# Second attention, even heads: masking scores on GpSimd and summing on ScalarE in place of a selection on VectorE

## The chip, the core and the metric

The program runs on one core of a Trainium2 chip. A core has TensorE (PE in the profile), VectorE (DVE), ScalarE (ACT), GpSimd (POOL) and SyncE (SP), which here issues the DMAs. The engines run side by side and meet through semaphores only. The metric is the device time of one execution in microseconds.

## What is computed

A small vision tower on 16 images of 256 x 256 values: a Haar wavelet stage, then layer 0 (causal attention with 16 heads of 16, a gated feed-forward part with SiLU), then layer 1 (attention with 16 heads of 64, relative positions and top-k, then a mixture of experts). The part that the change touches is layer 1's attention:

```python
scores = jnp.einsum('bhid,bhjd->bhij', q, k) * SCALE
scores = scores + jnp.einsum('bhid,ijd->bhij', q, rel_k)
top_vals = jax.lax.top_k(scores, TOPK)[0]          # TOPK = 64 of 256
threshold = top_vals[..., -1:]
scores = jnp.where(scores < threshold, -jnp.inf, scores)
attn = jax.nn.softmax(scores, axis=-1)
for i in range(ORDER):                             # ORDER = 3
    a_v = jnp.einsum('bhij,bhjd->bhid', attn, v_curr)
    if i == 0:
        a_v = a_v + jnp.einsum('bhij,ijd->bhid', attn, rel_v)
    v_curr = a_v
    res = res + alphas[i][None, :, None, None] * v_curr
```

So of each row of 256 scores the 64 largest are kept, the others count as nothing, and the kept ones are turned into weights with sum 1.

## The kernel before

After the wavelet stage the images are worked off in turns. One turn holds three images at once: `nxt` in layer 0, `now` in the scores and exponentials of layer 1's attention, `old` in the projection and gating behind it. At a turn's end all engines meet (`turn_end`; SP clears the semaphores and lets them go, L739). 16 turns have a `now`.

A turn goes over the 16 heads h of `now`; each head has four points, 4h to 4h+3, where a slice of the work of `nxt` and `old` is put in. A head's scores are 256 x 256, held as two tiles of 128 x 256 (t = 0, 1). What happens to head h:

- PE multiplies q and k of a pair of heads (`front`, in odd iterations) and ScalarE copies the two heads' scores out of PSUM (`scores_leave`, L1200). SP has read the relative terms back from DRAM (`rel_read`); GpSimd adds them (`rel_add`, L798, one 128x512 instruction a head). Scores of heads h+1 and h+2 are made in odd head h.
- VectorE (`threshold`) finds the 64th largest of each row in eight rounds: MAX8 gives the eight largest, MATCH_REPLACE strikes them out. Round 0 reads `scores` (L1524), the later ones `work` (L1527, L1535). After rounds 1, 3, 5 and 7 comes a point. The limit is the last value of round 7.
- GpSimd negates the row maximum (`negate`, L778), and ScalarE takes the exponentials of all scores (`exp1`, L1320) while VectorE is still in its rounds.
- VectorE (`select`) multiplies the exponentials by "score >= limit" and sums them (L1545, one SCALAR_TENSOR_TENSOR for each tile), and inverts the sums (L1553).
- GpSimd scales the weights by the inverted sums (`scale`, L811). SP writes them to DRAM and reads a skewed band back (`att_write`, `att_read`), PE transposes them (`probs_over`, `band_over`) and multiplies with v three times (`order`), ScalarE copying between (`avT_leave`, `av_leave`). This work on a pair of heads 2g and 2g+1 is done in the iterations 2g+2 and 2g+3.

Layer 0's attention, at the points, has the same shape without the limit: VectorE's maximum (L1454), ScalarE's exponential with sum (L1209), VectorE's reciprocal (L1462), GpSimd's scaling (`scale0`, L803).

Every engine's order is written out by hand in these loops; nothing is scheduled later. `scores` and `probs1` have four slots, `top`, `nmax1` and `sum1` two.

## Time and profile before

| | |
|---|---|
| median of 3 runs | 4043.5 us (4039.9 to 4043.84) |
| the profiled execution | 4046.14 us, span 4044.4 us |
| busy share of the span | PE 73%, DVE 89%, ACT 46%, POOL 35% |
| granted TensorE clock, mean | 0.842 of full |

The span runs from the first to the last instruction. The page's line of slices shows VectorE at nine tenths or more from the fourth of 40 slices to the 37th; ahead of that lies the wavelet stage, behind it the mixture of experts, which waits for its weights by DMA. A timeline row gives start and duration in microseconds, the engine, the line of the kernel, the operation and what it writes and reads; "x2" means two merged instructions, and what stands in brackets is idle time before it and what ended it. Durations of neighbours overlap a little, since an instruction starts while the one before it drains, so the step from start to start is the price of one.

### The profile page before, as it was taken

The page shows a single profiled execution, that of the slowest core. Times are in us where ns is not written, and L with a number is a line of the kernel's source. Part 1 is how long each engine was busy: PE and PEld are TensorE (multiplying, and loading weights), DVE is VectorE, ACT ScalarE, POOL GpSimd, SP SyncE. Part 2 cuts the span into 40 slices and gives each one's busy share as a digit, 9 for nine tenths or more (in the row PEclk, how much of TensorE's full clock was granted, in tenths as well). Part 3 has the DMA queues.
Part 4 walks back from the last instruction along what each step waited for, and adds up shares of the span by engine and source line. Part 5 has one row for each costly group of instructions (what it writes and reads, how often), then busy time and mean ns, then how long its engine had stood idle before and what let it go on. Part 6 is the DMA issues. An engine that isn't in the chain of part 4 may idle for free. (4 is left out here: it accounts for less than half of the span.)

```text
span 4044.4 us, 65690 instructions
## 1 busy us (share of the span) xinstructions
PE 2937.5 (73%) x17976; PEld 1942.3 (48%) x17976; DVE 3609.0 (89%) x14848; ACT 1878.9 (46%) x5687; POOL 1411.6 (35%) x2517
## 2 busy tenths in 40 slices
PE   0477777778777878777877877787777777765455
PEld 0244555555555555555555555455555555543222
DVE  7529999999999999999999999999999999999212
ACT  0235555555545555555555554555555555543100
POOL 0114333443434343434344343434343434433001
PEclk9867888888888888888888888898888888887677
DMA  6012322222222222222222222222222222222499
GB/s 202 26 36 69 96 77 86 72 88 87 78 83 83 91 70 91 77 89 76 87 72 88 87 81 81 83 92 70 92 79 87 75 86 82 80 86 87 145 384 317
DMA packets 362022, 396.17 MB, mean 98 GB/s; under 512 B 88851, under 2 KB 350518, under 8 KB 359734
## 3 DMA queue, kind: packets, MB, share of 16 engines
q1 hardware_dynamic: 357046, 387.78, 29.7%
q10 hardware_dynamic: 4608, 4.20, 0.3%
q8 instruction: 144, 2.36, 0.2%
q14 instruction: 224, 1.84, 0.2%
HBM read 202.62 MB, written 189.27 MB: 97 GB/s over the span
## 5 line engine op out<-in xcount | busy, mean ns | idle before, releaser
L1527 DVE MAX8 top<-work 128x8 f32<-128x256 f32 x3584 | 1329.5, 412 | 0.6
L1535 DVE MATCH_REPLACE8 work<-top,work 128x256 f32<-128x256 f32 x3072 | 1232.5, 408 | 0.0
L811 POOL TENSOR_SCALAR probs<-probs,rsum 128x256 f32<-128x256 f32 x512 | 239.7, 482 | 792.0 <-DVE rsum L1553 756.7
L798 POOL TENSOR_TENSOR scores<-scores,rel_in 128x512 f32<-128x512 f32 x256 | 323.1, 1283 | 521.6 <-ACT scores L1200 440.5
L1320 ACT ACTIVATE probs<-scores,nmax 128x256 f32<-128x256 f32 x512 | 231.8, 501 | 416.8 <-POOL nmax L778 416.2
L803 POOL TENSOR_SCALAR probs<-probs,rsum 128x128 f32<-128x128 f32 (+1 forms) x512 | 220.9, 451 | 481.5 <-DVE rsum L1462 481.4
L1200 ACT ACTIVATE probsT<-bank 128x384 f32<-128x384 f32 (+1 forms) x512 | 276.9, 545 | 202.2 <-PE bank L922 119.5
L1130 PE MATMUL bank<-probsT,av 128*64 128x256 f32 x2048 | 298.9, 416 | 91.2 <-ACT av L1200 87.8
L1085 PE MATMUL bank<-xnT,wqk 128*128 128x256 f32 x1024 | 327.5, 477 | 50.6 <-ACT xnT L1200 50.6
L1209 ACT ACTIVATE probs<-probs,nmax 128x128 f32<-128x128 f32 (+1 forms) x512 | 228.9, 455 | 135.6 <-DVE nmax L1454 135.6
L1545 DVE SCALAR_TENSOR_TENSOR probs<-scores,top,probs 128x256 f32<-128x256 f32 x512 | 269.0, 562 | 21.8 <-DVE top L1527 0.5
L1085 PEld LDWEIGHTS bank<-xnT,wqk 128*128 128x128 f32 x1024 | 239.6, 245 | 100.2 <-issue 54.9
L922 PE MATMUL bank<-ident,probs 128*128 128x128 f32 x768 | 163.6, 331 | 159.8 <-ACT yT L1238 151.9
L1097 PE MATMUL bank<-ident,probs 128*128 128x128 f32 x1024 | 182.6, 308 | 94.8 <-POOL probs L811 49.1
L1112 PE MATMUL bank<-ident,band 128*128 128x128 f32 x512 | 97.2, 322 | 197.4 <-issue 166.8
L1535 DVE MATCH_VALUE_LOAD work<-top,work 128x8 f32 x3072 | 235.2, 77 | 0.0
L1130 PEld LDWEIGHTS bank<-probsT,av 128*64 128x64 f32 x2048 | 131.4, 144 | 215.0 <-ACT av L1200 130.6
L787 POOL TENSOR_TENSOR lowT<-probsT,upper 128x256 f32<-128x256 f32 (+1 forms) x256 | 148.7, 603 | 218.1 <-ACT probsT L1200 217.7
L1524 DVE MAX8 top<-scores 128x8 f32<-128x256 f32 x512 | 191.8, 416 | 31.7 <-SPq L739 31.2
L1097 PEld LDWEIGHTS bank<-ident,probs 128*128 128x128 f32 x1024 | 138.3, 158 | 152.5 <-issue 80.2
L1535 DVE MATCH_REPLACE8 work<-top,scores 128x256 f32<-128x256 f32 x512 | 205.4, 409 | 0.0
L922 PEld LDWEIGHTS bank<-ident,probs 128*128 128x128 f32 x768 | 98.7, 164 | 218.9 <-issue 207.3
(205 smaller groups left out, 6590.4 us busy)
## 6 DMA issues: line engine op xcount, KB each, us to landing
rel_scr<-rel_sb SPq DMA_DIRECT2D x256, 383.0 KB, 2.5
rel_in<-rel_scr SPq DMA_DIRECT2D x256, 256.0 KB, 3.2
att_scr<-probs SPq DMA_DIRECT2D x256, 256.0 KB, 2.2
w_all<-in_w SPq DMA_DIRECT2D x32, 1024.0 KB, 14.3
w<-in_w SPq DMA_DIRECT2D x32, 1024.0 KB, 12.6
band<-att_scr SPq DMA_DIRECT2D x256, 127.0 KB, 2.3
img<-in_x SPq DMA_DIRECT2D x4, 1024.0 KB, 5.4
h_tok<-img SPq DMA_DIRECT2D x4, 1024.0 KB, 3.9
```

The lines of the kernel that those rows point to most:

```text
L798: pool.tensor_tensor(s, s, flat(rel_in[:, f % 2]), ALU.add).then_inc(s1_ready, 1)
L811: ins = pool.tensor_scalar(probs1[:, h % SLOTS, t, :], probs1[:, h % SLOTS, t, :], rsum1[:, h % 2, t:t + 1], 1.0, ALU.mult, ALU.mult)
L922: ins = pe.transpose(bank[0][:, i * P:(i + 1) * P], probs0[:, h % SLOTS0, i * P:(i + 1) * P], ident[:, :])
L1085: ins = pe.matmul(bank[2][:, i * T:(i + 1) * T], wqk1[:, c, at:at + P], src[:, c, :], start=(c == 0), stop=(c == NC - 1))
L1097: ins = pe.transpose(bank[4][:, kc * T + t * P:kc * T + (t + 1) * P], probs1[:, x % SLOTS, t, kc * P:(kc + 1) * P], ident[:, :])
L1130: ins = pe.matmul(outs[i], v, probsT1[:, i, kc, :], start=(kc == 0), stop=(k > 0 and kc == NT - 1))
L1200: act.activation(dst, src, ACT.Copy, **kw).then_inc(done, 1)
L1209: ins = act.activation(e, e, ACT.Exp, bias=nmax0[:, h % SLOTS0, t:t + 1], scale=-1.0, accum_out=sum0[:, t, h:h + 1])
L1320: ins = act.activation(probs1[:, h % SLOTS, t, :], scores[:, h % SLOTS, t, :], ACT.Exp, bias=nmax1[:, h % 2, t:t + 1])
L1527: last[t] = ch.step(dve.max(top[:, h % 2, t, r, :], src))
L1535: last[t] = ch.step(dve.match_replace(work[:, t, :], top[:, h % 2, t, r, :], src, NEG))
L1545: ins = dve.scalar_tensor_tensor(out=probs1[:, h % SLOTS, t, :], in0=scores[:, h % SLOTS, t, :], scalar=top[:, h % 2, t, ROUNDS - 1, 7:8], ...
```

## The change

In even heads the selection on VectorE is gone. GpSimd instead makes a tile `pen` that is -1e30 where a score is below the limit and 0 elsewhere, and adds it to the scores in place (`cut`). ScalarE takes the exponentials of these masked scores, which are 0 where masked, and sums them as it goes (`accum_out`). So an even head's exponentials can only follow its last round; `exp1` of both heads of a pair now stands in the odd iteration, behind its first point. VectorE inverts the even head's sums in the odd head, behind round 5 (`invert_sums`), and GpSimd scales the even head after the odd head's `rel_add`. SP reads the relative terms ahead of the even head's `att_write`. Heads 14 and 15 of an image both go to DRAM in the next turn. Odd heads keep the selection.

```diff
@@ Counts
-                self.x0, self.x1 = (-1 if old is not None else 0), (H1 - 2 if now is not None else -1)
+                self.x0, self.x1 = (-2 if old is not None else 0), (H1 - 3 if now is not None else -1)
+                self.s0 = -1 if old is not None else 0
...
-                return [h - 1] if self.x0 <= h - 1 <= self.x1 else []
+                return [x for x in ((-2, -1) if h == 0 else (h - 1,)) if self.x0 <= x <= self.x1]
@@ sync
-                        for x in n.spills(h):
-                            att_write(x)
                         for j in n.makes(h):
                             if h % 2:
                                 rel_read(2 * j)
                                 rel_read(2 * j + 1)
+                        for x in n.spills(h):
+                            att_write(x)
@@ gpsimd
+                    def cut(h):
+
+                        pool.wait_ge(limit_ready, h // 2 + 1)
+                        if h:
+                            pool.wait_ge(cut_ready, h // 2)
+                        for t in range(NT):
+                            ins = pool.tensor_scalar(pen[:, t, :], scores[:, h % SLOTS, t, :],
+                                                     top[:, h % 2, t, ROUNDS - 1, 7:8], NEG, ALU.is_lt, ALU.mult)
+                        ins.then_inc(pen_ready, 1)
+                        pool.wait_ge(pen_ready, h // 2 + 1)
+                        s = flat(scores[:, h % SLOTS])
+                        pool.tensor_tensor(s, s, flat(pen), ALU.add).then_inc(cut_ready, 1)
...
                                 for j in n.makes(h):
                                     rel_add(2 * j)
                                     rel_add(2 * j + 1)
+                                if now is not None:
+                                    scale(h - 1)
...
                         if now is not None and h + 1 < H1:
-                            scale(h)
+                            if h % 2:
+                                scale(h)
+                            else:
+                                cut(h)
                             negate(h + 1)
@@ scalar
+                        if h % 2 == 0:
+                            act.wait_ge(cut_ready, h // 2 + 1)
+                        if h % 2 == 0 and h - 2 >= n.s0:
+
+                            act.wait_ge(rsum_ready, h - 1)
                         for t in range(NT):
+                            total = {} if h % 2 else {"accum_out": sum1[:, 0, t:t + 1]}
                             ins = act.activation(probs1[:, h % SLOTS, t, :], scores[:, h % SLOTS, t, :], ACT.Exp,
-                                                 bias=nmax1[:, h % 2, t:t + 1])
+                                                 bias=nmax1[:, h % 2, t:t + 1], **total)
...
-                        if now is not None:
-                            exp1(h)
-                        point(4 * h)
+                        point(4 * h)
+                        if now is not None and h % 2:
+                            exp1(h - 1)
+                            exp1(h)
@@ vector
+                                if r == ROUNDS - 1 and h % 2 == 0 and t == NT - 1:
+                                    dve.max(top[:, h % 2, t, r, :], src).then_inc(limit_ready, 1)
+                                    continue
...
+                            if r == 5 and h % 2:
+                                invert_sums(h - 1)
+
+                    def invert_sums(h):
+                        if h % 2:
+                            dve.wait_ge(p1_ready, h // 2 + 1)
+                        else:
+                            dve.wait_ge(e1_ready, h + 1)
+                        if h - 2 >= n.s0:
+                            dve.wait_ge(scaled, n.s(h - 2))
+                        dve.reciprocal(rsum1[:, h % 2, :], sum1[:, h % 2, :]).then_inc(rsum_ready, 1)
...
-                        if now is not None:
+                        if now is not None and h % 2:
                             select(h)
```

On VectorE, from the last rounds of head 6 to the first of head 7, before and then now (L1545 and L1553 are the selection and its reciprocal; the changed kernel's L1557 and L1559 are the last round's MAX8, L1553 the first round's, L1581 the reciprocal):

```order
L1535 MATCH_REPLACE work<-top,work 128x256 x2
L1527 MAX top<-work 128x8 x2
L1545 SCALAR_TENSOR_TENSOR probs,sum<-scores,top,probs 128x256 x2
L1553 RECIPROCAL rsum<-sum 128x2
L1524 MAX top<-scores 128x8 x2
L1535 MATCH_REPLACE work<-top,scores 128x256 x2
```

```order
L1567 MATCH_REPLACE work<-top,work 128x256 x2
L1559 MAX top<-work 128x8
L1557 MAX top<-work 128x8
L1553 MAX top<-scores 128x8 x2
L1567 MATCH_REPLACE work<-top,scores 128x256 x2
...
L1567 MATCH_REPLACE work<-top,work 128x256 x2
L1581 RECIPROCAL rsum<-sum 128x2
L1559 MAX top<-work 128x8 x2
```

Three instructions stood between the last MAX8 of the even head and the first of the odd one; now none does, and the reciprocal stands two rounds before the odd head's end.

On GpSimd, the end of iteration 6 and iteration 7, before and then now (L803/L823 scale layer 0's weights, L811/L831 layer 1's; L798/L805 add the relative terms; L778/L785 negate the maximum; L813 and L818 are `cut`):

```order
L811 TENSOR_SCALAR probs<-probs,rsum 128x256 x2
L778 TENSOR_SCALAR nmax<-top 128x2
L803 TENSOR_SCALAR probs<-probs,rsum 128x128
...
L798 TENSOR_TENSOR scores<-scores,rel_in 128x512 x2
L803 TENSOR_SCALAR probs<-probs,rsum 128x128
...
L811 TENSOR_SCALAR probs<-probs,rsum 128x256 x2
L778 TENSOR_SCALAR nmax<-top 128x2
```

```order
L813 TENSOR_SCALAR pen<-scores,top 128x256 x2
L818 TENSOR_TENSOR scores<-scores,pen 128x512
L785 TENSOR_SCALAR nmax<-top 128x2
L823 TENSOR_SCALAR probs<-probs,rsum 128x128
...
L805 TENSOR_TENSOR scores<-scores,rel_in 128x512 x2
L831 TENSOR_SCALAR probs<-probs,rsum 128x256 x2
L823 TENSOR_SCALAR probs<-probs,rsum 128x128
...
L831 TENSOR_SCALAR probs<-probs,rsum 128x256 x2
L785 TENSOR_SCALAR nmax<-top 128x2
```

The even head's scaling went from ahead of the odd head's negated maximum to behind the additions of the relative terms, and the cut took its place.

On ScalarE the order holds 34 table loads (ACT_TABLE_LOAD, between the functions Exp and Silu) where it held 64: four a turn in heads 11 to 13 became two.

## Rows read from the trace of the kernel before

**Rows 1.** Page, part 1: busy us (share) and instructions of each engine.

```profile
PE 2937.5 (73%) x17976; PEld 1942.3 (48%) x17976; DVE 3609.0 (89%) x14848; ACT 1878.9 (46%) x5687; POOL 1411.6 (35%) x2517
```

**Rows 2.** Windows: length, busy us (count) by engine, clock, DMA.

```profile
1900.00:2100.00 200.00, 160.76 (x966) 107.80 (x966) 196.85 (x828) 106.06 (x320) 78.46 (x140) 0.86 0.27 85
```

**Rows 3.** Waits of VectorE: engine, place, releaser; us, times, longest.

```profile
DVE top L1524 <- SPq L739: 31.2, 16, 21.2
```

**Rows 4.** Timeline, VectorE, end of head 14: start, us, instruction, count.

```profile
2007.51 0.74 DVE L1527 MAX8 top<-work 128x8 f32<-128x256 f32 x2
2008.17 0.07 DVE L1535 MATCH_VALUE_LOAD work<-top,work 128x8 f32 x1
...
2011.83 0.75 DVE L1527 MAX8 top<-work 128x8 f32<-128x256 f32 x2
...
2013.62 0.17 DVE L1553 RECIPROCAL rsum<-sum 128x2 f32<-128x2 f32 x1
2013.70 0.42 DVE L1524 MAX8 top<-scores 128x8 f32<-128x256 f32 x1
```

**Rows 5.** Timeline, VectorE: selection of head 8, start of head 9.

```profile
2152.20 0.93 DVE L1545 SCALAR_TENSOR_TENSOR probs<-scores,top,probs 128x256 f32<-128x256 f32 x1
...
2153.85 0.42 DVE L1524 MAX8 top<-scores 128x8 f32<-128x256 f32 x1
```

**Rows 6.** Groups, GpSimd by shape: count, busy us, mean ns, idle before.

```profile
L798 POOL TENSOR_TENSOR scores<-scores,rel_in 128x512 f32<-128x512 f32 x256 | 323.1, 1283 | 521.6 <-ACT scores L1200 440.5 <-DMA rel_in<-rel_scr 81.1
L811 POOL TENSOR_SCALAR probs<-probs,rsum 128x256 f32<-128x256 f32 x512 | 239.7, 482 | 792.0 <-DVE rsum L1553 756.7 <-SPq L737 35.3
...
L778 POOL TENSOR_SCALAR nmax<-top 128x2 f32<-128x2 f32 x256 | 49.8, 194 | 2.4 <-DVE top L1524 1.8
L750 POOL TENSOR_TENSOR rstd<-vareps,mhalf 128x2 f32<-128x2 f32 x48 | 33.8, 703 | 99.1 <-DVE vareps L1414 97.8
```

**Rows 7.** Groups, ScalarE: both attentions' exponentials, accumulator read.

```profile
L1320 ACT ACTIVATE probs<-scores,nmax 128x256 f32<-128x256 f32 x512 | 231.8, 501 | 416.8 <-POOL nmax L778 416.2
...
L1209 ACT ACTIVATION_READ_ACCUMULATOR probs<-probs,nmax 128x1 f32 x512 | 102.2, 200 | 0.0
```

**Rows 8.** Timeline, VectorE, then GpSimd: end of head 5.

```profile
2111.14 1.06 DVE L1545 SCALAR_TENSOR_TENSOR probs<-scores,top,probs 128x256 f32<-128x256 f32 x1
...
2112.12 1.48 DVE L1545 SCALAR_TENSOR_TENSOR probs<-scores,top,probs 128x256 f32<-128x256 f32 x1
...
2113.73 0.42 DVE L1524 MAX8 top<-scores 128x8 f32<-128x256 f32 x1
...
2110.64 2.68 POOL L798 TENSOR_TENSOR scores<-scores,rel_in 128x512 f32<-128x512 f32 x2
```

**Rows 9.** Timeline, ScalarE, GpSimd, VectorE in turn: head 7.

```profile
2131.97 0.90 ACT L1320 ACTIVATE probs<-scores,nmax 128x256 f32<-128x256 f32 x2
...
2136.82 1.08 ACT L1200 ACTIVATE scores<-bank 128x512 f32<-128x512 f32 x2 [0.58 <-PE bank L1066]
...
2137.50 2.51 POOL L798 TENSOR_TENSOR scores<-scores,rel_in 128x512 f32<-128x512 f32 x2 [4.61 <-ACT scores L1200]
...
2140.11 0.45 DVE L1545 SCALAR_TENSOR_TENSOR probs<-scores,top,probs 128x256 f32<-128x256 f32 x1
```

**Rows 10.** Timeline, GpSimd, then VectorE: head 9 to head 10.

```profile
2160.97 2.50 POOL L798 TENSOR_TENSOR scores<-scores,rel_in 128x512 f32<-128x512 f32 x2 [4.67 <-ACT scores L1200]
...
2164.78 0.48 DVE L1545 SCALAR_TENSOR_TENSOR probs<-scores,top,probs 128x256 f32<-128x256 f32 x1
...
2165.80 0.42 DVE L1524 MAX8 top<-scores 128x8 f32<-128x256 f32 x1
```

**Rows 11.** Timeline, ScalarE, GpSimd, VectorE in turn: head 15.

```profile
2239.13 0.60 ACT L1267 ACTIVATE big<-bank 128x512 f32<-128x512 f32 x1 [1.58 <-PE bank L1009]
...
2240.82 2.50 POOL L798 TENSOR_TENSOR scores<-scores,rel_in 128x512 f32<-128x512 f32 x2 [7.32 <-ACT scores L1200]
...
2243.16 0.48 DVE L1545 SCALAR_TENSOR_TENSOR probs<-scores,top,probs 128x256 f32<-128x256 f32 x1
```

More of the change, by code:

```diff
@@ L489, in build @@
         nmax1_ready = bsem("rowmax1_negated")
+        limit_ready = bsem("limits1_found")
+        pen_ready = bsem("penalties1_ready")
+        cut_ready = bsem("scores1_cut")
         att_out = [bsem(f"att_written{i}") for i in range(2)]
@@ L584, in s @@
             def s(self, x):
-                return x - self.x0 + 1
+                return x - self.s0 + 1
             def m(self, g):
@@ L633, in build @@
             work = ssb("work", [P, NT, T])
+            pen = ssb("pen", [P, NT, T])
             top = ssb("top", [P, 2, NT, ROUNDS, 8])
@@ L685, in att_write @@
                     def att_write(x):
-                        sp.wait_ge(scaled, n.s(x))
+                        if x >= n.s0:
+                            sp.wait_ge(scaled, n.s(x))
                         if x - 2 >= n.x0:
@@ L731, in turn @@
                     if now is not None:
-                        sp.wait_ge(att_back[(H1 - 2) % 2], 16 * n.x_like(H1 - 2))
+                        for x in (H1 - 4, H1 - 3):
+                            sp.wait_ge(att_back[x % 2], 16 * n.x_like(x))
                     sp.wait_ge(arrived, 4)
@@ L1089, in probs_over @@
                     def probs_over(x):
-                        if x >= n.x0:
+                        if x >= n.s0:
                             pe.wait_ge(scaled, n.s(x))
@@ L1102, in band_over @@
                         for x in (2 * g, 2 * g + 1):
-                            if x >= n.x0:
-                                pe.wait_ge(att_back[x % 2], 16 * n.x_like(x))
-                            if x >= n.x0:
-                                pe.wait_ge(scaled, n.s(x))
+                            pe.wait_ge(att_back[x % 2], 16 * n.x_like(x))
                         if g > n.g0:
@@ L1297, in scores_leave @@
                         act.wait_ge(s1_ps, n.j(f // 2))
-                        if f >= SLOTS and now is not None:
-                            act.wait_ge(p1_ready, f - SLOTS + 1)
+                        if f >= SLOTS and now is not None and f % 2:
+                            act.wait_ge(p1_ready, (f - SLOTS) // 2 + 1)
                         leave(flat(scores[:, f % SLOTS]), bank[1 + f % 2][:, :], s1_left)
@@ L1549, in select @@
                         ins.then_inc(p1_ready, 1)
-                        dve.wait_ge(p1_ready, h + 1)
-                        if h - 2 >= n.x0:
-                            dve.wait_ge(scaled, n.s(h - 2))
-                        dve.reciprocal(rsum1[:, h % 2, :], sum1[:, h % 2, :]).then_inc(rsum_ready, 1)
+                        invert_sums(h)
                     for h in range(H1):
```

## The prediction

> **What bounds the kernel now.** I read the page's first part, then a window of the steady stretch, then VectorE's waits, and only then timelines. VectorE is busy for 3609.0 of 4044.4 us [rows 1], and in a window of 200 us for 196.85 while PE has 160.76, ScalarE 106.06 and GpSimd 78.46 [rows 2]. From 300 to 3700 us VectorE hardly waits: the largest regular wait is the one at the turn boundary, 31.2 us in 16 times [rows 3]. So a microsecond taken off VectorE in attention 1 is a microsecond of the span, until another engine comes late. The others follow it head by head: ScalarE stood idle 416.8 us before its exponentials of attention 1, 416.2 of them for GpSimd's negated maximum [rows 7], which VectorE's first MAX8 of a head releases.
>
> Below, "start of head h" is VectorE's first MAX8 on its scores, and "the selection" is the pair of SCALAR_TENSOR_TENSOR on L1545 at its end.
>
> **What is removed.** 16 images x 8 even heads = 128 selections. The last MAX8 pair of head 14 starts at 2011.83 and head 15 starts at 2013.70, 1.87 us later [rows 4]. Where another instruction follows a MAX8 pair directly it starts 0.66 us after the pair (2007.51 to 2008.17, same group). So one even selection, its wait and its reciprocal are worth 1.87 - 0.66 = 1.21 us: 128 x 1.21 = 155 us. One place pays more today: head 8, where its selection overlaps GpSimd's mask multiply. There 2153.85 - 2152.20 = 1.65 us pass from selection to next head [rows 5] against 1.02 in odd heads with no GpSimd tensor op beside them (2164.78 to 2165.80, [rows 10]): 0.63 x 16 = 10 us more. Removed: 165 us.
>
> **What VectorE gets.** The even heads' reciprocal moves into the next head, behind round 5. It starts at 2013.62 and the next instruction at 2013.70 [rows 4]: 0.08 us, with its wait 0.09, x 128 = 11 us. It waits for the even head's exponentials, which must be done about 6 x 1.44 us = 8.7 us into the odd head (three rounds lie between the MAX8 pairs at 2007.51 and 2011.83, [rows 4], so 4.32 / 3 = 1.44 each). That leaves 154 us, if nothing comes late.
>
> **What GpSimd gets.** Two TENSOR_SCALAR 128x256 and one TENSOR_TENSOR 128x512 for each even head. The nearest rows are 482 ns for a multiply of that size and 1283 ns for the addition [rows 6]. No compare with a per-partition limit is in the trace. Below I bound it by 194 ns, the same kind on two elements; above by a pow that takes 703 ns on two elements where a multiply takes 194 [rows 6], so 0.51 dearer, 0.99 us. I take 0.48, the row of equal shape. The cut then takes 2 x 0.48 + 1.28 + about 0.2 for three semaphores = 2.4 us (1.9 to 3.5) after the even head's last MAX8, beside VectorE's first rounds of the odd head. MAX8 and MATCH_REPLACE last as long beside GpSimd work as alone, so I charge nothing there. All this is 128 x 2.2 = 285 us of GpSimd's idle time.
>
> **What ScalarE gets.** The even exponentials go behind the odd head's first point, and each now also reads an accumulator: 200 ns by [rows 7], half hidden, so about 1.0 us for the pair instead of 0.9. Both heads together take 1.8 us and end at the earliest 2.4 + 1.8 = 4.2 us into the odd head, early enough for the reciprocal at 8.7. In heads 11 to 13 two of four table loads a turn disappear, since fewer changes between Exp and Silu remain; ScalarE waits there, so nothing. But the work behind the exponentials, above all the copy of the next pair's scores out of PSUM, comes later, and that is where I expect to pay. SP's reads of the relative terms now stand ahead of the wait for the even head's scaling, and both transfers of heads 14 and 15 move into the next turn, behind the same barrier; their readers have slack, no charge.
>
> **Where the gain leaks.** GpSimd's two additions (L798) for the next pair come near the end of the odd head. When they meet the odd selection, both stretch: in head 5 the additions run from 2110.64 for 2.68 us, the two L1545 instructions take 1.06 and 1.48 us, and the next head starts 2113.73 - 2111.14 = 2.59 us after the selection instead of 1.02 [rows 8]. A full collision costs 1.57 us. Every odd head starts 1.21 us earlier relative to work anchored in the even head, and ScalarE has up to 0.9 us more ahead of the copy. So the additions move 1.2 to 2.1 us towards the selection:
> - Head 7: ScalarE is already late (its exponentials at 2131.97 have no idle time before them). Additions start 2137.50, selection 2140.11, 2.61 us later [rows 9]. Moved by 1.6 (2.1 less most of the wait of 0.58 us for PE ahead of the scores copy, same group), they run from 1.0 before it to 1.5 behind it: 1.0 us.
> - Head 9: 2164.78 - 2160.97 = 3.81 us [rows 10]. Moved by 1.2, and by up to 1 more as head 7's scaling is late: 0.7 us.
> - Head 15: 2243.16 - 2240.82 = 2.34 us [rows 11]. Here a wait of 1.58 us for PE (same group) absorbs ScalarE's share, so it moves by 1.2: the second addition falls on the selection, and head 14's scaling (0.94 us) stands behind it before the turn can end: 1.3 us.
> - Head 5 already collides and stays, with one more scaling behind it: 0.2. Heads 1, 3, 11 and 13 have more room: 0.3 together.
> That is 3.5 us a turn, x 16 = 56 us.
>
> One page of the Trainium skill, "GPSIMD Engine Reference", section "Key points", states the reason: GpSimd shares its SBUF interfaces with VectorE and contends with VectorE instructions that have two SBUF inputs or run in a 2-port mode. The trace agrees: 1.06 and 1.48 us beside the additions [rows 8], 0.48 alone [rows 10]. By this rule alone, which speaks for dropping selections and says nothing of lateness, the sum would be the full 154 us; by the rows it is 98.
>
> **The sum.** -155 - 10 + 11 + 56 = -98 us. The profiled execution took 4046.1 us (span 4044.4 and 1.7 around it): 3948. The median of the runs, 4043.5, is 2.6 lower: 3945.5, say 3946.
>
> **Rivals.**
> A, nothing leaks: PE's and ScalarE's gaps absorb the delay. For it: ScalarE waits before most exponentials [rows 7], and there are gaps behind them [rows 9, 11]. Against it: head 7 has no idle time ahead. -154 us: 3890.
> B, half of the leak more: heads 1, 3 and 13 collide fully too, 3 x 1.57 x 16 = 75 us, because the cut holds ScalarE until it is done and everything behind it is released by it. Against it: the additions have more than 3.5 us of room there. -98 + 75: 4020.
> C, slower: every odd selection collides and the next head's MAX8 waits for its scores. Place: the chain cut, exponentials, scores copy, addition. Price: 7 pairs (head 5 pays already) x 1.57 x 16 = 176 us for the collisions, and where the scores are later than the head's end still more, say 0.2 x 128 = 26 us: -154 + 202 = +48, 4092. It decides when the compare takes over about 2.4 us: 2 x 2.4 + 1.3 for the cut, then 1.8 exponentials, some 1.6 copies (0.4, 1.1) and 1.3 addition fill the 10.9 us up to the selection. The pow row shows that a GpSimd operation can be far from its neighbours; the multiply rows and the simple form speak against it.
> The same page of the Trainium skill, section "Elementwise - side-by-side cycle accounting", says that data-dependent branching costs some 12 cycles an element against about 1.8 for a tight loop. Estimated from it at 1.2 GHz, a branching compare would take 256 x 12 / 1.2 = 2.6 us, and C would come true; no row here shows a compare.
>
> **Chances.** Forecast (3915 to 3985) 0.57, A 0.22, B 0.14, C 0.05, and 0.02 for no visible change, where leaks eat all of it by chance. About 0.2% is what runs of this kernel can tell from nothing. Range: from just above A, 3895, to 3998, which leaves out C, most of B and the lower edge of A. Faster 0.93, same 0.02, slower 0.05.
>
> **What would show it.** L1545's successor has 256 instructions instead of 512 and the step from an even head's last MAX8 pair to the next head is 0.66 us. GpSimd's compare takes about 0.48 us (C needs over 2.4) and the cut ends about 2.4 us into the odd head. VectorE has no new wait over 1 us a turn on its scores or on the moved reciprocal. The odd selections of heads 7, 9 and 15 last longer than 0.48 us each beside L798's successor, those of 1, 3, 11 and 13 do not. The forecast is wrong if they all stay at 0.48 (A) or all stretch (B, C), or if VectorE's idle time in the steady stretch rises.

## The result and the profile after

The changed kernel takes 4022.5 us (median of 5 runs, 4011.3 to 4026.6) against 4040.3 for the kernel before in the same session: 0.9946 of it, interval 0.9934 to 0.9957. It is faster, by 0.5% where 2.4% were forecast: the profiled execution shows a span of 4020.6 us instead of 4044.4, 24 us less where 98 were expected. The time lies outside the stated range.

The changed kernel's page:

```profile
span 4020.6 us, 65662 instructions
...
PE 2947.9 (73%) x17976; PEld 1949.0 (48%) x17976; DVE 3544.2 (88%) x14336; ACT 1844.6 (46%) x5913; POOL 1874.2 (47%) x2901
```

VectorE's waits there (engine, place, releaser; us in total, times, longest):

```profile
DVE cur L1501 <- PE bank L1025: 56.0, 16, 22.6
...
DVE top L1553 <- SPq L746: 33.3, 16, 18.6
...
DVE rsum L1581 <- ACT probs L1348: 6.9, 8, 1.8
```

GpSimd's costliest groups (count, busy us, mean ns, idle before), against [rows 6]:

```profile
L805 POOL TENSOR_TENSOR scores<-scores,rel_in 128x512 f32<-128x512 f32 x256 | 328.3, 1303 | 567.5 <-ACT scores L1222 567.5
L813 POOL TENSOR_SCALAR pen<-scores,top 128x256 f32<-128x256 f32 x256 | 293.2, 1145 | 318.5 <-DVE top L1557 306.0
L831 POOL TENSOR_SCALAR probs<-probs,rsum 128x256 f32<-128x256 f32 x512 | 259.1, 519 | 91.6 <-DVE rsum L1581 76.9 <-SPq L744 14.7
...
L818 POOL TENSOR_TENSOR scores<-scores,pen 128x512 f32<-128x512 f32 x128 | 162.8, 1272 | 10.7
```

ScalarE's exponentials, against [rows 7]:

```profile
L1348 ACT ACTIVATE probs<-scores,nmax 128x256 f32<-128x256 f32 x512 | 241.3, 497 | 153.5 <-POOL nmax L785 149.9 <-POOL scores L818 1.7 <-issue 1.6
```

and the odd heads' selection on VectorE:

```profile
L1588 DVE SCALAR_TENSOR_TENSOR probs<-scores,top,probs 128x256 f32<-128x256 f32 x256 | 202.4, 826 | 9.2
```

VectorE is 64.8 us less busy than in [rows 1], but idle for 4020.6 - 3544.2 = 476 us instead of 435. A wait for PE that was not there before stands first (L1501). The new compare (L813) takes 1145 ns, not 482. ScalarE's idle time before its exponentials fell from 416.8 to 153.5 us: it now often comes to them late itself, and what wait is left is still for GpSimd. And the remaining 256 selection instructions take 826 ns on average, against 484 where nothing disturbs them (the median of the kernel before).

What was removed is there in full. VectorE's timeline of the changed kernel, from head 12 to head 13:

```profile
2192.17 0.42 DVE L1559 MAX8 top<-work 128x8 f32<-128x256 f32 x1
2192.50 0.41 DVE L1557 MAX8 top<-work 128x8 f32<-128x256 f32 x1
2192.83 0.73 DVE L1553 MAX8 top<-scores 128x8 f32<-128x256 f32 x2
```

The first MAX8 of head 13 starts 0.66 us after the last pair began, as computed. To see where the gain goes, I took the start of every head (the first MAX8 on its scores) in both traces and averaged each head's length over the 14 middle turns:

| head | 0 | 2 | 4 | 6 | 8 | 10 | 12 | 14 | sum |
|---|---|---|---|---|---|---|---|---|---|
| before | 13.97 | 13.86 | 15.38 | 13.26 | 12.56 | 15.42 | 11.95 | 11.98 | 108.4 |
| after | 12.80 | 12.65 | 14.29 | 12.06 | 10.81 | 14.09 | 10.75 | 10.75 | 98.2 |

| head | 1 | 3 | 5 | 7 | 9 | 11 | 13 | 15 | sum |
|---|---|---|---|---|---|---|---|---|---|
| before | 11.96 | 14.79 | 17.38 | 14.24 | 11.95 | 11.95 | 15.21 | 12.85 | 110.3 |
| after | 13.21 | 15.89 | 17.38 | 16.07 | 12.22 | 12.37 | 18.60 | 13.60 | 119.3 |

The even heads give 10.2 us a turn (the forecast's 165 / 16 = 10.3). The odd heads take 9.0 back, where the forecast had 0.7 for the reciprocal and 3.5 for the leak. That leaves 1.2 us a turn, 19 of the 24 us.

**The cut.** GpSimd's timeline behind that same head 12 (which ended at 2192.83):

```profile
2193.01 2.36 POOL L813 TENSOR_SCALAR pen<-scores,top 128x256 f32<-128x256 f32 x2 [1.66 <-DVE top L1557]
2195.45 1.27 POOL L818 TENSOR_TENSOR scores<-scores,pen 128x512 f32<-128x512 f32 x1
2196.70 0.19 POOL L785 TENSOR_SCALAR nmax<-top 128x2 f32<-128x2 f32 x1
```

It is done at 2196.72, 3.89 us into the odd head, not 2.4. The odd head's negated maximum comes behind it, 4.06 us in, where it was 1.28 before.

**The selection of head 1**, VectorE, then GpSimd:

```profile
2039.45 0.69 DVE L1588 SCALAR_TENSOR_TENSOR probs<-scores,top,probs 128x256 f32<-128x256 f32 x1
...
2040.07 1.48 DVE L1588 SCALAR_TENSOR_TENSOR probs<-scores,top,probs 128x256 f32<-128x256 f32 x1
...
2041.67 0.42 DVE L1553 MAX8 top<-scores 128x8 f32<-128x256 f32 x1
...
2038.58 2.68 POOL L805 TENSOR_TENSOR scores<-scores,rel_in 128x512 f32<-128x512 f32 x2 [4.21 <-ACT scores L1222]
2041.25 1.10 POOL L831 TENSOR_SCALAR probs<-probs,rsum 128x256 f32<-128x256 f32 x2
```

The two additions run into the selection as in [rows 8], which had been charged in the main to heads 7, 9 and 15: 2041.67 - 2039.45 = 2.22 us instead of 1.02.

**Heads 11 to 13, the largest loss.** ScalarE, PE and VectorE in turn, after; head 11 starts at 2169.71 and head 13 at 2192.83:

```profile
2174.48 0.51 ACT L1348 ACTIVATE probs<-scores,nmax 128x256 f32<-128x256 f32 x1 [4.77 <-POOL nmax L785]
...
2176.54 1.00 ACT L1273 ACTIVATE xnT<-bank,beta,gamma 128x256 f32<-128x256 f32 x2
...
2176.69 0.69 PE L1174 MATMUL bank<-ident,avT 128*128 128x128 f32 x2 [4.19 <-ACT avT L1222]
2177.59 3.78 PE L1012 MATMUL bank<-xnT,fc 128*128 128x256 f32 x8 [0.21 <-ACT xnT L1273]
...
2203.34 0.69 PE L1025 MATMUL bank<-fc2b,ones 1*128 1x256 f32 x2
...
2204.07 0.69 DVE L1501 SCALAR_TENSOR_TENSOR cur<-bank,cur 128x512 f32<-128x512 f32 x1 [2.52 <-PE bank L1025]
```

and the same instructions before, where head 11 starts at 2181.22 and head 13 at 2205.13:

```profile
2182.53 0.91 ACT L1320 ACTIVATE probs<-scores,nmax 128x256 f32<-128x256 f32 x2 [4.88 <-POOL nmax L778]
...
2183.60 1.01 ACT L1251 ACTIVATE xnT<-bank,beta,gamma 128x256 f32<-128x256 f32 x2
...
2211.48 0.69 PE L1000 MATMUL bank<-fc2b,ones 1*128 1x256 f32 x2
...
2213.77 0.68 DVE L1472 SCALAR_TENSOR_TENSOR cur<-bank,cur 128x512 f32<-128x512 f32 x1
```

L1273 (L1251 before) is layer 0's normalised input leaving PSUM. It stands behind the exponentials in ScalarE's order, and starts 6.83 us into head 11 instead of 2.38: 3.5 us of this are ScalarE's longer wait for the negated maximum, 1.0 the even head's exponentials. PE has waited 4.19 us for the copy just ahead of it and 0.21 for it, multiplies nearly without a break from then on (the feed-forward part: 64 multiplications of 256 columns, with the second attention's work between), and ends the sum at 2204.03, 11.2 us into head 13. Before it ended at 2212.17, 7.0 us into it, and VectorE, which adds that sum at its point behind round 5, took it at 8.64 us. Now VectorE gets there earlier and waits 2.52 us. This wait costs 56.0 us in 16 times, of which 22.6 is one wait in the first turn that the kernel before has too (22.3 there).

How long PE needs from L1273 to the end of the sum depends on its granted clock. Two turns of the changed kernel (length, busy us and count by engine, PE first; then clock and DMA):

```profile
1956.88:1983.33 26.45, 26.08 (x142) 19.22 (x142) 24.88 (x103) 15.99 (x43) 11.92 (x17) 0.93 0.26 81
2176.54:2204.03 27.49, 27.13 (x142) 19.67 (x142) 24.87 (x103) 15.98 (x43) 11.95 (x17) 0.89 0.24 77
```

PE is idle for 0.4 us in both. Head 13 takes 17.87 us in the first and 18.92 in the second, so about 1 us of its spread over the turns goes with the clock. The clock doesn't explain the wait itself: in the same stretch of the kernel before it was 0.88 to 0.94 as well.

### The profile page after: what moved, and what is told of

Read it like the earlier page. It is cut to its first block and busy times, and to the rows that moved or that the text cites. A ratio compares the mean times of both kernels' runs of the same rounds, so it can differ in the third digit from the quotient of the medians.

```text
span 4020.6 us, 65662 instructions
## 1 busy us (share of the span) xinstructions
PE 2947.9 (73%) x17976; PEld 1949.0 (48%) x17976; DVE 3544.2 (88%) x14336; ACT 1844.6 (46%) x5913; POOL 1874.2 (47%) x2901
## 5 line engine op out<-in xcount | busy, mean ns | idle before, releaser
L1559 DVE MAX8 top<-work 128x8 f32<-128x256 f32 x3456 | 1287.3, 412 | 0.6
L805 POOL TENSOR_TENSOR scores<-scores,rel_in 128x512 f32<-128x512 f32 x256 | 328.3, 1303 | 567.5 <-ACT scores L1222 567.5
L813 POOL TENSOR_SCALAR pen<-scores,top 128x256 f32<-128x256 f32 x256 | 293.2, 1145 | 318.5 <-DVE top L1557 306.0
L1152 PE MATMUL bank<-probsT,av 128*64 128x256 f32 x2048 | 308.0, 426 | 89.3 <-ACT av L1222 87.9
L1110 PE MATMUL bank<-xnT,wqk 128*128 128x256 f32 x1024 | 342.5, 494 | 16.8 <-ACT xnT L1222 16.8
L823 POOL TENSOR_SCALAR probs<-probs,rsum 128x128 f32<-128x128 f32 (+1 forms) x512 | 209.2, 427 | 295.5 <-DVE rsum L1491 295.0
L1348 ACT ACTIVATE probs<-scores,nmax 128x256 f32<-128x256 f32 x512 | 241.3, 497 | 153.5 <-POOL nmax L785 149.9
L831 POOL TENSOR_SCALAR probs<-probs,rsum 128x256 f32<-128x256 f32 x512 | 259.1, 519 | 91.6 <-DVE rsum L1581 76.9
L1110 PEld LDWEIGHTS bank<-xnT,wqk 128*128 128x128 f32 x1024 | 247.3, 252 | 70.9 <-issue 22.2
L1122 PEld LDWEIGHTS bank<-ident,probs 128*128 128x128 f32 x1024 | 147.1, 167 | 228.7 <-POOL probs L831 145.2
L1329 ACT ACTIVATE qkT<-bank,bqk 128x256 f32<-128x256 f32 x256 | 107.3, 470 | 293.2 <-PE bank L1110 293.2
L1174 PE MATMUL bank<-ident,avT 128*128 128x128 f32 x512 | 119.2, 317 | 143.6 <-ACT avT L1222 107.4
L1553 DVE MAX8 top<-scores 128x8 f32<-128x256 f32 x512 | 190.3, 413 | 34.0 <-SPq L746 33.3
## 6 DMA issues: line engine op xcount, KB each, us to landing
w_all<-in_w SPq DMA_DIRECT2D x32, 1024.0 KB, 14.2
```

What stands on the lines that cost most here:

```text
L805: pool.tensor_tensor(s, s, flat(rel_in[:, f % 2]), ALU.add).then_inc(s1_ready, 1)
L813: ins = pool.tensor_scalar(pen[:, t, :], scores[:, h % SLOTS, t, :], top[:, h % 2, t, ROUNDS - 1, 7:8], NEG, ALU.is_lt, ALU.mult)
L823: ins = pool.tensor_scalar(e, e, rsum0[:, t, h:h + 1], 1.0, ALU.mult, ALU.mult)
L831: ins = pool.tensor_scalar(probs1[:, h % SLOTS, t, :], probs1[:, h % SLOTS, t, :], rsum1[:, h % 2, t:t + 1], 1.0, ALU.mult, ALU.mult)
L1110: ins = pe.matmul(bank[2][:, i * T:(i + 1) * T], wqk1[:, c, at:at + P], src[:, c, :], start=(c == 0), stop=(c == NC - 1))
L1122: ins = pe.transpose(bank[4][:, kc * T + t * P:kc * T + (t + 1) * P], probs1[:, x % SLOTS, t, kc * P:(kc + 1) * P], ident[:, :])
```

## Experiments

Each ran against the kernel before on the same chip, in groups; ratios are to it.

**1. The cut left out but for one tiny instruction.**

```diff
-                        for t in range(NT):
-                            ins = pool.tensor_scalar(pen[:, t, :], ..., NEG, ALU.is_lt, ALU.mult)
-                        ...
-                        pool.tensor_tensor(s, s, flat(pen), ALU.add).then_inc(cut_ready, 1)
+                        pool.tensor_scalar(pen[:, 0, 0:2], top[:, h % 2, :, ROUNDS - 1, 7], 1.0, 1.0, ALU.mult,
+                                           ALU.mult).then_inc(cut_ready, 1)
```

> The changed kernel, but GpSimd's mask is left out: one multiply on two elements stands in place of the two compares and the addition, so even heads are not masked. Orders and waits stay. Theory 1 (the cut is long, 3.9 us into the odd head, and ScalarE, which waits for it, holds everything behind): exponentials start about 1.3 us into the odd head, VectorE's wait for the feed-forward sum in head 13 (3.3 us a turn) goes, and most odd selections are free again: a turn of 209 to 212 us where it is 217.5, 3890 to 3935 in all. Theory 2 (the new order on ScalarE costs by itself, both exponentials behind the odd head's first point): little comes back, 3990 or more.

Measured: 3963.2, ratio 0.9799 (0.9785 to 0.9814); a turn takes 213.7 us (mean of the 14 middle ones) against 217.5. Between the two theories: leaving the cut out is worth 59 us, and about 75 us more are missing to the full gain of 154 though no cut is there. Head 13 is down to 16.2 us, head 1 to 12.1, but head 7 stays at 16.2. Some of the 59 us may be the clock and not the cut: from layer 0's input in head 11 to the end of the sum it was 0.93 to 1.00 here, and 0.88 to 0.94 in the changed kernel.

**2. A multiply in place of the compare.**

```diff
-   top[:, h % 2, t, ROUNDS - 1, 7:8], NEG, ALU.is_lt, ALU.mult)
+   top[:, h % 2, t, ROUNDS - 1, 7:8], 0.0, ALU.mult, ALU.mult)
```

> The changed kernel with one edit: the compare with the limit is a multiply (operations mult and mult with 0 in place of is_lt and mult with -1e30), same shapes, so the mask is 0 and even heads are not masked. It gives the forecast's own premise, a cut of 2.4 us. Theory 1: the instruction takes 0.48 us instead of 1.145, the cut ends 2.6 us into the odd head instead of 3.9, head 13's wait shrinks from 3.3 to about 2, collisions in heads 1 and 7 shrink: 3950 to 3975. Theory 2: 4005 to 4020. If the forecast failed by the compare alone it gives 3946.

Measured: 3979.0, ratio 0.9841 (0.9826 to 0.9856). The instruction and the wait for PE in this run's trace:

```profile
L813 POOL TENSOR_SCALAR pen<-scores,top 128x256 f32<-128x256 f32 x256 | 119.1, 478 | 352.7 <-DVE top L1557 352.7
```

```profile
DVE cur L1501 <- PE bank L1025: 33.9, 16, 21.0
```

The time lies 4 us above theory 1's range and far from theory 2's. This is the forecast's own premise on the chip: 478 ns, and a cut that ends 2.47 us into the odd head. So the wrong price alone cost 43 us of the 76 by which the forecast missed; 33 are left.

**3. The odd head's exponentials first, in every pair.**

```diff
@@ gpsimd, cut and its caller
                         ins.then_inc(pen_ready, 1)
+                        negate(h + 1)
                         pool.wait_ge(pen_ready, h // 2 + 1)
...
@@ scalar
-                            exp1(h - 1)
                             exp1(h)
...
                         point(4 * h + 1)
+                        if now is not None and h % 2:
+                            exp1(h - 1)
```

> The changed kernel with true mask and a new order: GpSimd negates the odd head's maximum between the compares and the addition of the cut; ScalarE takes the odd head's exponentials first, then its copy and the layer 0 point, and only then the even head's. Theory 1 in its in-order form (what costs is not the cut but what stands behind it on ScalarE): odd exponentials start about 2.7 us into the head instead of 4.8 to 8, the layer 0 work in head 11 starts some 3 us earlier, head 13's wait of 3.3 us goes, so at least 50 us: 3940 to 3975. Rival (GpSimd's and ScalarE's sheer load is what counts): within 8 us of 4022.

Measured: 4020.2, ratio 0.9941 (0.9923 to 0.9959), no gain, which the rival had foretold, and far outside theory 1's range. But the rival's reason, load, is not what the waits show. VectorE's waits of this run:

```profile
DVE rsum L1583 <- ACT probs L1349: 62.3, 36, 6.1
...
DVE cur L1503 <- PE bank L1026: 30.3, 6, 22.2
```

The wait for PE is nearly gone (one of 22.2 us in the first turn is in the 30.3), and a new one stands in its place: the reciprocal waits for the even head's exponentials, 36 times and 62.3 us, nearly all of it in heads 7 and 1. Head 13 fell from 18.6 to 16.9 us, head 7 rose from 16.1 to 17.2 and head 1 from 13.2 to 13.6. Two deadlines pull in opposite directions, in different heads.

**4. The mask from a minimum instead of a compare.**

```diff
-   top[:, h % 2, t, ROUNDS - 1, 7:8], NEG, ALU.is_lt, ALU.mult)
+   top[:, h % 2, t, ROUNDS - 1, 7:8], 0.0, ALU.subtract, ALU.min)
...
+                        pool.tensor_scalar(flat(pen), flat(pen), -NEG, 1.0, ALU.mult, ALU.mult).then_inc(pen_ready, 1)
```

> The changed kernel with the mask built without a compare: min(score - limit, 0) by one TENSOR_SCALAR a tile, then one multiply by 1e30 on 128x512, then the addition. Same output. If only the compare is dear on GpSimd: 0.48 us for each of the first two, about 0.9 for the multiply, 1.27 for the addition, a cut of 3.4 us instead of 3.9: 4005 to 4018. If min is as dear as the compare: 1.15 each, a cut of 4.8 us, and by theory 1 slower than 4022, 4035 to 4060.

Measured: 4040.7, ratio 0.9997 (0.9987 to 1.0006); by shape:

```profile
L813 POOL TENSOR_SCALAR pen<-scores,top 128x256 f32<-128x256 f32 x256 | 289.4, 1144 | 299.0 <-DVE top L1559 299.0
...
L817 POOL TENSOR_SCALAR pen<-pen 128x512 f32<-128x512 f32 x128 | 79.1, 618 | 11.2
```

The second case: subtract and minimum are as dear as compare and multiply. 0.6 us more of cut take all that was gained. From the multiply to the compare to this, the cut ends 2.5, 3.9 and 4.5 us into the odd head and the time is 3979, 4022 and 4041: some 30 us for each microsecond, of the 128 that a full wait in every pair would cost.

**5. Experiment 3's order in heads 11 and 13 alone.**

```diff
+LATE = (11, 13)
...
+                        if now is not None and h in LATE:
+                            exp1(h - 1)
```

> The changed kernel, with the order of the earlier experiment (odd head's exponentials first, its negated maximum ahead of the cut's addition, the even head's exponentials behind the next layer 0 point) in heads 11 and 13 alone. Theory 3: the loss has separate places, and head 13's wait for the feed-forward sum comes from ScalarE holding layer 0's normalised copy in head 11 behind the exponentials; in the other heads the new order only made the even exponentials late. Then the period of head 13 falls from 18.8 to 16.4 us and that of head 11 from 12.4 to 12.0, the others stay: 2.8 us a turn, 45 us in all, 3970 to 3985. Rival (the wait moves on to the next deadline, whatever the order, since PE's work of heads 11 to 14 is the bound): head 15 or the next turn gives it back, 4010 to 4022.

Measured: 3985.4, ratio 0.9851 (0.9837 to 0.9866), 37 us less than the changed kernel. Head 13 takes 16.9 us, head 11 12.0, the others stay. The wait:

```profile
DVE cur L1508 <- PE bank L1029: 29.9, 9, 22.0
```

So the order in heads 11 and 13 made the wait in head 13, and it did not move on. That it is head 11's part of the edit is read from the chain of instructions above; no run changed head 11 alone. Two turns of this run, in the same stretch as above and at nearly the same clocks:

```profile
1934.26:1960.84 26.58, 25.95 (x142) 19.25 (x142) 26.44 (x112) 17.07 (x47) 11.82 (x18) 0.94 0.26 81
2150.83:2178.29 27.46, 27.09 (x142) 19.66 (x142) 26.74 (x112) 17.06 (x47) 11.82 (x18) 0.89 0.25 77
```

PE needs as long as before, 26.6 and 27.5 us, but starts 2.2 us earlier in head 11. Head 13 takes 16.11 and 16.99 us, 1.8 and 1.9 less at like clock, so the gain is the order's and not the clock's.

**6. The second addition behind the odd head's scaling.**

```diff
                                     rel_add(2 * j)
-                                    rel_add(2 * j + 1)
...
                             negate(h + 1)
+                        if h % 2:
+                            for j in n.makes(h):
+                                rel_add(2 * j + 1)
```

> The changed kernel, with GpSimd's second addition of relative terms in each odd head moved behind the odd head's scaling and the next negated maximum, where its scores are needed only a head later. Theory (collisions of additions with the selection cost what the stretched selections show): heads 1, 5 and 7 pay 1.2, 1.5 and 1.7 us above 1.02 now; the first addition still meets the selection in head 7 and 1 in part. 2.5 to 4 us a turn, 3960 to 3985. Rival (the selection's stretch is only lateness: what is won there is lost by waiting for scores, since the first addition is as late): under 10 us, 4012 or more.

Measured: 3980.5, ratio 0.9841 (0.9825 to 0.9858). 42 us less than the changed kernel, with the selections at

```profile
L1590 DVE SCALAR_TENSOR_TENSOR probs<-scores,top,probs 128x256 f32<-128x256 f32 x256 | 153.3, 634 | 9.2
```

Heads 1, 3 and 5 gave 0.8 each, heads 7, 11 and 13 0.3 to 0.4; head 15 took 0.65 back, because the second addition now stands at the turn's end, where it ends 13.1 us into the head, behind VectorE's last work at 12.7.

**7. The same edit in the kernel before.**

```diff
                                     rel_add(2 * j)
-                                    rel_add(2 * j + 1)
...
+                        if h % 2:
+                            for j in n.makes(h):
+                                rel_add(2 * j + 1)
```

> The kernel before, with the second addition of relative terms moved behind the scaling and the negated maximum. It prices one full collision by itself: in head 5 the selection takes 2.59 us to the next head and should take 1.1 to 1.3, the rest unchanged: 1.3 to 1.5 us a turn, 4015 to 4022. If a stretched selection costs nothing the time stays at 4041.

Measured: 4017.6, ratio 0.9936 (0.9921 to 0.9952). Head 5 again, VectorE and GpSimd, against [rows 8]:

```profile
2099.43 1.05 DVE L1547 SCALAR_TENSOR_TENSOR probs<-scores,top,probs 128x256 f32<-128x256 f32 x1
...
2100.41 0.47 DVE L1547 SCALAR_TENSOR_TENSOR probs<-scores,top,probs 128x256 f32<-128x256 f32 x1
...
2101.01 0.75 DVE L1526 MAX8 top<-scores 128x8 f32<-128x256 f32 x2
...
2098.93 1.27 POOL L798 TENSOR_TENSOR scores<-scores,rel_in 128x512 f32<-128x512 f32 x1
...
2102.24 1.27 POOL L798 TENSOR_TENSOR scores<-scores,rel_in 128x512 f32<-128x512 f32 x1
```

From selection to next head 1.58 us instead of 2.59, not the 1.1 to 1.3 expected: the first addition still stretches the first tile's instruction to 1.05 us, the second tile's is free. Head 5 explains 16 x 1.0 us. The profiled execution was the slowest of the four, 19 us faster than the kernel before's, so head 5 is most of what this trace can show; for the rest of the 28 it shows no place.

**8. Both edits together.**

> Both edits together: the order in heads 11 and 13, and the second addition behind the scaling. If the two losses are separate the gains add: 3915 to 3945. If both are one bound seen twice (ScalarE's and PE's chain), no more than the better of the two.

Measured: 3936.9, ratio 0.9733 (0.9719 to 0.9748), with a true mask: the gains add (37 + 42, and 86 measured), and this version beats both kernels. Its selections:

```profile
L1597 DVE SCALAR_TENSOR_TENSOR probs<-scores,top,probs 128x256 f32<-128x256 f32 x256 | 151.0, 625 | 9.2
```

**9 and 10. Both edits, with the multiply in place of the compare, and with the tiny cut.**

The cut of experiment 2 (9) and that of experiment 1 (10) are put into the version of experiment 8, so neither has a true mask.

> The version with both edits (order in heads 11 and 13, second addition behind the scaling), and the compare replaced by a multiply with 0, so even heads are not masked. If the compare's length costs wherever ScalarE waits for the cut: heads 1, 5, 7 and 15 gain again, 1 to 2.5 us a turn, 3900 to 3922. If the two edits have already taken what the compare cost: 3930 to 3940.

Measured: 3931.2, ratio 0.9718 (0.9702 to 0.9734), the second case.

> The same version with the whole cut left out but for one multiply on two elements, so even heads are not masked. It is the nearest to the full gain of the removed selections, 154 us from the run before, plus some 20 us that the moved addition gave in the kernel before: 3870 to 3895 if nothing else is late. If exponentials of both heads in the odd iteration cost by themselves (head 7, where they start late in any case): 3900 to 3920.

Measured: 3925.4, ratio 0.9703 (0.9682 to 0.9723), outside both ranges, on the slow side. With the two edits in, the compare's length costs hardly anything (6 us between 8 and 9) and the whole cut some 12 us. Even that is not sure to be length: experiment 11 below, whose cut is as long as experiment 8's, took 3923.2 us in its one run. What stays is in head 7 (15.9 us, where the kernel before has 14.2) and head 15 (14.2 against 12.9).

In head 7 the trace shows what is late. ScalarE, then VectorE, in a head 7 that starts at 2267.34:

```profile
2276.84 0.38 ACT L1223 ACTIVATE av<-bank 128x256 f32<-128x256 f32 x1 [0.78 <-PE bank L1175]
...
2278.37 0.50 ACT L1349 ACTIVATE probs<-scores,nmax 128x256 f32<-128x256 f32 x1
...
2279.49 0.17 DVE L1585 RECIPROCAL rsum<-sum 128x2 f32<-128x2 f32 x1 [2.25 <-ACT probs L1349]
```

ScalarE first copies out what PE delivers, then does layer 0's work of the point, 1.2 us which the new order has put ahead of the exponentials, and VectorE's reciprocal waits for them. This wait is 11.7 us in 9 times, nearly all in head 7; there the odd selection collides with the first addition too. How late PE delivers goes with its clock. The 14 us around this start of head 7 (second row), and around that of another turn (first row):

```profile
1421.28:1435.28 14.00, 11.17 (x89) 7.30 (x90) 14.00 (x62) 9.20 (x37) 3.63 (x10) 0.76 0.37 117
2262.36:2276.36 14.00, 10.41 (x60) 6.68 (x61) 14.00 (x62) 6.33 (x26) 3.63 (x10) 0.54 0.39 124
```

At 0.76 the exponentials start 7.7 us into the head and the head takes 14.5 us, at 0.54 they start at 11.0 and it takes 17.5. The other middle turns lie between, but for one of 18.4 us at 0.58. The kernel before keeps head 7 at 14.2 to 14.4 us through all of them. So the new order has made head 7 wait for a chain that depends on PE's clock; no run changed either alone, and how the loss divides between them stays open.

**11 and 12. What on GpSimd is dear** (one run each, for the instruction's length, from the version of experiment 8).

```diff
-   top[:, h % 2, t, ROUNDS - 1, 7:8], NEG, ALU.is_lt, ALU.mult)
+   top[:, h % 2, t, ROUNDS - 1, 7:8], 0.0, ALU.subtract, ALU.mult)
...
+   top[:, h % 2, t, ROUNDS - 1, 7:8], None, ALU.is_lt)
```

> A look at one instruction's length: the version with both edits, with subtract and mult (by 0) in place of is_lt and mult, so even heads are not masked. If GpSimd's dear operations are compares and minima alone: 0.48 us as for mult and mult. If all that is not mult and mult is dear: 1.14 us.

```profile
L814 POOL TENSOR_SCALAR pen<-scores,top 128x256 f32<-128x256 f32 x256 | 290.7, 1148 | 379.2 <-DVE top L1566 379.2
```

> The same look with is_lt alone and no second operation, so the mask is 0 or 1 and adds 1 where it should exclude. If the dearness is the compare's own: about 1.1 us. If it comes from pairing a compare with a second operation: 0.5 us.

```profile
L814 POOL TENSOR_SCALAR pen<-scores,top 128x256 f32<-128x256 f32 x256 | 233.9, 925 | 390.7 <-DVE top L1566 390.7
```

Subtract and multiply take 1148 ns, as much as compare and multiply (1145) or subtract and minimum (1144); a compare alone 925. Multiply and multiply takes 478. So it is not the compare alone that is dear; of the pairs tried only multiply and multiply is cheap.

## Why the prediction was wrong

- **Removed, 165 us, and VectorE's reciprocal, 11 us: right.** Even heads gave 10.2 us a turn; an odd head that nothing disturbs, as head 11 in experiment 5, rose from 11.95 to 12.0. (The wait at the turn's end, read as 31.2 us, is 10.0 us between 300 and 3700 us; the rest is one wait in the first turn. Nothing in the sum hung on it.)
- **"I take 0.48, the row of equal shape": wrong, and its upper bound of 0.99 too.** 1.145 us. All of GpSimd's large TENSOR_SCALAR rows were multiply and multiply, so equal shape said nothing of other operations. The one row with another pair, add and multiply on two elements (L762 of the kernel before), took 193 ns like the multiplies of that size, so it gave no warning either. The cut took 3.9 us instead of 2.4. Worth 43 us (experiment 2).
- **"Early enough for the reciprocal at 8.7": nearly right for that deadline, and the only one that I checked besides the scores.** The exponentials of both heads end 6.0 us into the odd head at the earliest (head 3) and 10.7 in head 7, not at 4.2; the reciprocal still waited only 6.9 us in all. But behind the exponentials in ScalarE's order also stands layer 0's input to the feed-forward part, whose sum VectorE takes two heads later. From there to the end of the sum PE is idle for 0.4 us only, so a later start is a later end. This term was missing from the sum; it is worth 37 us with the long cut (experiment 5), and with the short one the wait is still 33.9 - 21.0 = 13 us in the trace. There head 13 took 2.0 us a turn more than in the kernel before, 33 us in all, as much as the forecast still missed by.
- **Where the gain leaks, 56 us: mechanism right, places and size off.** Head 7 lost 1.8 us, not 1.0; head 1 lost 1.25 and head 3 1.1, together charged under 0.3, some 0.4 of head 3's ahead of the selection, at an instruction shown in the last section; heads 9 and 15 lost 0.3 and 0.75, charged 0.7 and 1.3. With the cut as short as assumed head 1 loses 0.3 (experiment 2), so its collision came with the compare. Moving one addition gave 42 us. The step that failed here is "the additions move 1.2 to 2.1 us": measured from the head's start (mean of the 14 turns) they moved 4.4 us in head 1, 2.7 in head 3, 3.5 in head 11 and 3.6 in head 13; with the short cut still 3.0 in head 1 and 2.3 in head 13, and 2.0 in the other two. And the "room" of rival B was counted from start to start: in head 3 the additions start 4.2 us ahead of the selection and last 2.5, which leaves 1.7.
- **Rival B** came near in time (4020) and named the right holder, ScalarE waiting for the cut, and heads 1 and 3 did collide; but head 13, which it had collide too, was a wait for PE, and lost 3.4 us where B had 1.6. So that its time fits is partly luck. Chance 0.14 was too low for a premise that rested on an operation which no row showed.
- **Rival C's threshold** (2.4 us a compare) was not reached. The estimate from the Trainium skill, "GPSIMD Engine Reference", section "Elementwise - side-by-side cycle accounting", was 2.6 us for a branching compare. The trace shows 1.145 us, so that rule does not apply to it. The Trainium skill's rule on the shared interfaces (same page, section "Key points") held: the selection's instructions take 0.69 and 1.48 us beside additions, and about 0.48 apart from them.

## What to carry to other kernels

Price an operation that moves to another engine by that operation, not by its shape; where no row has it, keep both ends and let the range follow. When a wait is put into an in-order engine, go through everything behind it in the program's order to the next wait, and follow each to its reader, however far off. And before moving work off the busiest engine, look for what the helper's two-input work does to the instructions that stay: here one addition moved by some 2 us was worth 28 us in the kernel before and 42 in the changed one.

## What the hardware showed that I had not expected

- GpSimd's TENSOR_SCALAR on 128x256 floats: 478 ns for multiply and multiply, 1144 to 1148 for is_lt and multiply, subtract and minimum, subtract and multiply, 925 for is_lt alone. A multiply and multiply on 128x512 took 618 ns, 0.14 us more than on half of it.
- A selection on VectorE that begins during one of GpSimd's relative additions is held until that addition is over. In 97 of 117 such cases in the changed kernel, and 35 of 47 in the kernel before, it ended 0.28 to 0.29 us after the addition it began in (2100.48 after 2100.20 in experiment 7), whether that addition had 0.3 or 1.2 us to go. The others began in an addition's last 0.2 us and ended 0.30 to 0.46 us after it or, where the second addition followed at once, again 0.28 to 0.29 us after that one. The addition itself takes 1.27 us as a rule and 1.49 at most.
- It is not the selection alone. In head 3 of the changed kernel a VectorE TENSOR_SCALAR on two elements (L1443), which takes 0.17 us when nothing disturbs it, took 1.19 beside the additions:

```profile
2068.98 1.19 DVE L1443 TENSOR_SCALAR vareps_e<-meanvar_e 128x2 f32<-128x2 f32 x1
```

- Summing along costs ScalarE 0.10 us for each exponential on 128x256: in head 11 above, the even head's two take 0.50 us each from start to start (2174.48, 2174.99, 2175.48), the odd head's 0.40, though the ACTIVATION_READ_ACCUMULATOR of each lasts 0.19.
